# Two norms in one pass before the second layer, and routers that transpose rows in place with two buffers

### Which function is being tuned?

```python
def _layernorm(x, eps=1e-05):
    m = jnp.mean(x, -1, keepdims=True)
    v = jnp.var(x, -1, keepdims=True)
    return (x - m) / jnp.sqrt(v + eps)

def _ln(x, g, b):
    return (x - mean(x)) * jax.lax.rsqrt(var(x) + 1e-05) * g + b

def _L1_xattn_ref(xx, ...):
    x = _ln(xx, ln1_g, ln1_b)
    x = x + _mha(x, x, ...)          # 16 heads of 32, self-attention, then an ffn
    ...

def _L1_ffn_ref(x, w_g, c_fc, c_proj):
    logits = xt @ w_g                # 2048 x 256 by 256 x 8
    top_v, top_i = jax.lax.top_k(logits, 2)
    ...                              # ranks in each expert, experts, weighted sum
def _L3_ffn_ref(x, wg, w1, b1, w2, b2):
    gates = jax.nn.softmax(xt @ wg, axis=-1)
    expert_idx = jnp.argmax(gates, axis=-1)
    ...

x = x + _L1_xattn_ref(_layernorm(x), ctx_512, ...)   # a norm of a norm
x = x + _L1_ffn_ref(_layernorm(x), ...)
...
x = x + _L3_ffn_ref(_layernorm(x), ...)
```

### What was edited?

The first call of `layer_norm_rows` is gone. The second now reads the residual rows, and `norm_again` turns the reciprocal root of the first norm into the product of both norms' factors: the variance of the normed rows follows from the variance of the source. In the routers, TensorE transposes the rows where they lie, so VectorE has no part in the stage; `xT` has two buffers; the transposes of the next group are issued ahead of the multiplications of this one; the loops over the groups are unrolled; and the first transposes stand ahead of the wait for the weights.

```diff
-def copy_group(act, g, xT, psT, gains, turned, copied, xT_read, reads):
+def copy_group(act, g, xT, psT, gains, turned, copied, xT_read, reads, ring=1):
     for q in range(2):
         if q == 0 and xT_read is not None:
-            act.wait_ge(xT_read, after(g * reads))
+            act.wait_ge(xT_read, after((g - ring + 1) * reads))
...
-        layer_norm_rows(nc, k, k.x, y, None)
-        layer_norm_rows(nc, k, y, y, ("L1_xattn_ln1_g", "L1_xattn_ln1_b"), a)
+        layer_norm_rows(nc, k, k.x, y, ("L1_xattn_ln1_g", "L1_xattn_ln1_b"), a, twice=True)
...
+def norm_again(dve, step, norm):
+    rstd, var, dif, nw = (norm[:, 7 + j, :] for j in range(4))
+    step(dve.tensor_tensor(dif, rstd, rstd, ALU.mult))
+    step(dve.scalar_tensor_tensor(out=var, in0=var, scalar=-EPS, in1=dif, op0=ALU.add, op1=ALU.mult))
+    step(dve.tensor_scalar(var, var, EPS, None, ALU.add))
+    step(dve.tensor_scalar(nw.bitcast(I32), var.bitcast(I32), 1, None, ALU.logical_shift_right))
+    step(dve.tensor_scalar(dif.bitcast(I32), nw.bitcast(I32), -1.0, float(ROOT_SEED), ALU.mult, ALU.add))
+    for _ in range(NEWTON):
+        step(dve.scalar_tensor_tensor(out=nw, in0=dif, scalar=-0.5, in1=var, op0=ALU.mult, op1=ALU.mult))
+        step(dve.tensor_tensor(nw, nw, dif, ALU.mult))
+        step(dve.scalar_tensor_tensor(out=dif, in0=nw, scalar=1.5, in1=dif, op0=ALU.add, op1=ALU.mult))
+    step(dve.tensor_tensor(rstd, rstd, dif, ALU.mult))
...
                 row_norms(dve, step, src, norm, 0, T)
+                if twice:
+                    norm_again(dve, step, norm)
...
-        xn = sb("xn", [P, GT, D])
-        xT = sb("xT", [P, KD, GN])
+        xT = sb("xT", [P, 2, KD, GN])
...
-            @block.vector
-            def _(dve):
-                with dve.Fori(0, G) as g:
-                    normalise_group(dve, g, xn, rows, None, turned, normed)
-
             @block.scalar
             def _(act):
-                with act.Fori(0, G) as g:
-                    copy_group(act, g, [xT], psT, [None], turned, copied, logits_ready, GT)
+                for g in range(G):
+                    copy_group(act, g, [xT[:, g % 2]], psT, [None], turned, copied,
+                               logits_ready if g >= 2 else None, GT, ring=2)

             @block.tensor
             def _(pe):
-                pe.wait_ge(w_loaded, after(16))
-                with pe.Fori(0, G) as g:
-                    turn_group(pe, g, k, xn, psT, normed, turned, copied, 1)
-                    pe.wait_ge(copied, after((g + 1) * 2))
+                def turn(g):
+                    pe.wait_ge(copied, after(2 * g))
                     for u in range(GT):
                         for c in range(KD):
-                            mm = pe.matmul(k.ps[:, 2, bass.ds((g * GT + u) * E, E)], xT[:, c, u * P:(u + 1) * P],
+                            m = pe.transpose(psT[:, u // 2, (u % 2 * KD + c) * P:(u % 2 * KD + c + 1) * P],
+                                             rows[:, g * GT + u, c * P:(c + 1) * P], k.ident[:, :])
+                        m.then_inc(turned, 1)
+
+                turn(0)
+                pe.wait_ge(w_loaded, after(16))
+                for g in range(G):
+                    pe.wait_ge(copied, after((g + 1) * 2))
+                    if g + 1 < G:
+                        turn(g + 1)
+                    for u in range(GT):
+                        for c in range(KD):
+                            mm = pe.matmul(k.ps[:, 2, (g * GT + u) * E:(g * GT + u + 1) * E], xT[:, g % 2, c, u * P:(u + 1) * P],
                                            wgs[:, c, :], start=(c == 0), stop=(c == KD - 1))
                         mm.then_inc(logits_ready, 1)
```

More of the change, by code:

```diff
@@ L1387, in _, with layer_norm_rows @@
             dve.tensor_tensor(k.x[:, :, :], k.x[:, :, :], rows[:, :, :], ALU.add)
-def layer_norm_rows(nc, k, src, dst, gain, a=None, keep=None):
+def norm_again(dve, step, norm):
[10 more added lines that the diff above has]
+    step(dve.tensor_tensor(rstd, rstd, dif, ALU.mult))
+def layer_norm_rows(nc, k, src, dst, gain, a=None, keep=None, twice=False):
     with ExitStack() as held:
@@ L2223, in route @@
         wgs = sb("wgs", [P, KD, E])
-        xn = sb("xn", [P, GT, D])
-        xT = sb("xT", [P, KD, GN])
+        xT = sb("xT", [P, 2, KD, GN])
         psT = k.ps[:, 0:2, :]
-        with stage(nc, "w_loaded", "normed", "turned", "copied", "logits_ready", "zeroed", "filled") as (
-                block, w_loaded, normed, turned, copied, logits_ready, zeroed, filled):
+        with stage(nc, "w_loaded", "turned", "copied", "logits_ready", "zeroed", "filled") as (
+                block, w_loaded, turned, copied, logits_ready, zeroed, filled):
             @block.gpsimd
```

### Where does the old version spend its time?

How to read it: one execution, slowest core, us unless ns; L and a number is a source line. 1 busy time by engine, 2 the same in 40 slices (tenths; PEclk the granted TensorE clock), 3 DMA queues, 4 the chain that set the end, 5 groups by cost and what they waited for, 6 DMA issues and landing times. The chain is left out here.

```text
span 3668.2 us, 52708 instructions
## 1 busy us (share of the span) xinstructions
PE 2816.7 (77%) x16078; PEld 2309.8 (63%) x16078; DVE 2214.5 (60%) x4620; ACT 1282.8 (35%) x2563; POOL 712.6 (19%) x921
## 2 busy tenths in 40 slices
PE   6975979999997589762888387889698799786363
PEld 4842468888886458662888365458674498555363
DVE  4646468888876656651676465865466754653364
ACT  1410257776752123210332023545223453211231
POOL 1011011221231011203332301221101211100443
PEclk7987989999998789885889688999899999895677
DMA  0010022222210000012321201000000000100332
GB/s 31 5 47 25 18 58 57 57 57 57 57 31 25 9 6 8 25 58 93 109 77 52 63 3 58 1 12 0 31 1 18 1 1 6 48 3 26 127 107 76
DMA packets 70762, 141.50 MB, mean 39 GB/s; under 512 B 11889, under 2 KB 44649, under 8 KB 69481
## 3 DMA queue, kind: packets, MB, share of 16 engines
q1 hardware_dynamic: 66025, 127.31, 11.5%
q0 software_dynamic: 4608, 12.59, 1.1%
HBM read 81.08 MB, written 25.17 MB: 29 GB/s over the span
## 5 line engine op out<-in xcount | busy, mean ns | idle before, releaser
L299 PE MATMUL ps<-w2h,hh 128*128 128x256 f32 x896 | 272.7, 304 | 90.2 <-DVE hl L293 63.4
L1304 DVE TENSOR_REDUCE neg<-ps 128x1 f32<-128x1024 f32 x256 | 313.0, 1223 | 22.2 <-PE ps L1217 19.8
L299 PE MATMUL ps<-xh,w1h 128*128 128x512 f32 (+2 forms) x704 | 260.5, 370 | 80.5 <-ACT hw L2510 26.0
L1269 ACT ACTIVATE pr<-ps,neg 128x1024 f32<-128x1024 f32 x256 | 285.2, 1114 | 97.2 <-DVE neg L1304 96.6
L1244 PE MATMUL ps<-V,pT 128*128 (+1 forms) x2304 | 287.1, 271 | 4.2 <-ACT pT L1278 4.2
L1244 PEld LDWEIGHTS ps<-V,pT 128*128 128x128 f32 x2304 | 286.1, 197 | 6.4 <-ACT pT L1278 5.0
L300 PE MATMUL ps<-w2l,hh 128*128 128x256 f32 x896 | 263.0, 294 | 0.0
L301 PE MATMUL ps<-w2h,hl 128*128 128x256 f32 x896 | 262.5, 293 | 0.0
L300 PE MATMUL ps<-xl,w1h 128*128 128x512 f32 (+2 forms) x704 | 254.3, 361 | 0.0
L301 PE MATMUL ps<-xh,w1l 128*128 128x512 f32 (+2 forms) x704 | 252.9, 359 | 0.0
L299 PEld LDWEIGHTS ps<-w2h,hh 128*128 128x128 f32 x896 | 182.0, 203 | 104.3 <-issue 96.6
(11 more groups left out here) (332 smaller groups left out, 6410.5 us busy)
## 6 DMA issues: line engine op xcount, KB each, us to landing
qst<-parts SPq DMA_DIRECT2D x128, 128.0 KB, 2.4
kst<-parts SPq DMA_DIRECT2D x128, 128.0 KB, 2.4
w1s<-in_L_ffn_c_fc SPq DMA_DIRECT2D x8, 1024.0 KB, 5.9
w2s<-in_L_ffn_c_proj SPq DMA_DIRECT2D x8, 1024.0 KB, 8.8
w1s<-in_L_ffn_w SPq DMA_DIRECT2D x8, 1024.0 KB, 7.0
w2s<-in_L_ffn_w SPq DMA_DIRECT2D x8, 1024.0 KB, 9.5
sent<-zeros SPq DMA_DIRECT2D x7, 1024.0 KB, 6.7
xs<-sent SPq DMA_DIRECT2D x8, 640.0 KB, 3.9
```

Source lines behind the costliest of these rows:

```text
L299: pe.matmul(out, lh, rh, start=start, stop=False)
L1269: act.activation(pr[:, n % 4, :], k.ps[:, 2 * (n % 2):2 * (n % 2) + 2, :].rearrange("p a n -> p (a n)"), ACT.Exp, bias=neg[:, n % 2:n % 2 ...
L1304: dve.tensor_reduce(neg[:, n % 2:n % 2 + 1], k.ps[:, 2 * (n % 2):2 * (n % 2) + 2, :], AX.XY, ALU.max, negate=True).then_inc(max_done, 1)
```

### How long did it take before?

| what | value |
|---|---|
| time, median of 3 runs | 3672.36 us (3669.99 to 3673.28) |
| the profiled execution | 3669.99 us, span 3668.2 us, mean granted TensorE clock 0.858 |
| busy over the span | PE 2816.7 us, DVE 2214.5 us, ACT 1282.8 us, POOL 712.6 us |
| 329 to 374 us: the opening of the second layer | PE 0.03 us busy, DVE 39.84 us; granted clock 0.53 |
| 384 to 394 us: the projections after it | PE 10.00 us busy; granted clock 1.00 |
| 1633 to 1659 us: logits of the first router | PE 21.68 us busy, DVE 3.90, ACT 4.78; granted clock 0.50 |
| 3368 to 3393 us: logits of the second router | PE 21.68 us busy; granted clock 0.50 |
| weights of a router, issue of the load | 1631.33 and 3365.93 us; 1.8 to 2.1 us to landing |
| VectorE's first copy in a router's stage | starts at 1631.67 and 3366.26 us |
| first router: fill with zeros (5 MB) | DMA busy from about 1632.5 to 1647.5 us |
| first operation of the stage after the logits | 1659.57 and 3393.86 us |

### What happened to the run time?

The edit saved 0.63% of the run time.

| | before | after |
|---|---|---|
| time, median of 6 runs | 3672.82 us (3669.99 to 3676.95) | 3649.68 us (3646.91 to 3653.24) |
| profiled execution | 3669.99 us, span 3668.2, mean granted clock 0.858 | 3648.93 us, span 3647.0, clock 0.861 |
| busy: PE, DVE | 2816.7, 2214.5 us | 2810.6, 2193.4 us |

The ratio is 0.9937, with a 95% interval from 0.9924 to 0.9949: 23.1 us less. The forecast was 3651.5 us; the terms that it added up came to 20.6 us less.

The account below looks back on a forecast made before the run. The prediction held that one engine sets each barrier-separated stage, VectorE the norms and TensorE the routers' logits. Its terms gave 3672.4 - 11.6 - 9.0 = 3651.8 us; it forecast 3651.5 us, between 3645 and 3656.

Parts of the forecast that it names:

- The norms' term: Second layer's norms, VectorE alone: 14.72 us go, 15 chained small steps of 3.15 us come, net 11.6 us off.
- The routers' logits: Logits stage of each router, set by TensorE: 4.5 us off each, 9.0 us for both.
- The start: Start of each router's logits: TensorE can begin near 1631.7 instead of 1633.77 us, 2.1 us earlier.
- The work in the loop: Groups of the logits loop: work stays at 1.95 us of transposes and 3.43 us of multiplications per group.
- three waits of 0.79 us for ScalarE's copies: Logits loop: next transposes fill the wait for ScalarE's copy, so three of four waits go, 2.4 us per router.
- The reason for the start: Start of the logits: TensorE's first transposes wait until the weights have landed, not for the rows; 2.1 us.
- The copies inside the loop: Logits loop: VectorE's copies were hidden but for the first, so no separate saving was counted for them.
- a rise within the logits: Routers: denser multiplications raise the clock from 0.50, up to some 5 us more off each; chance one in eight.
- The feared fall of the mean clock: Shifted stages: mean clock lower by 0.01 over 2817 us of TensorE work, costing about 33 us, giving 3685 us.

### Why the time came out as it did

**The main cause.** TensorE now works through the routers' logits almost without waiting, and VectorE takes the statistics and passes over the rows of the second layer's norms once where it did so twice. Each of these stages is set by that one engine and ends in a barrier, so the time came off the whole. The norm of a norm as one pass is 11.6 us of it: from the first statistics to the pass with gain and bias it is 11.75 us where it was 23.34, and with this part alone the kernel took 3667.20 us against 3675.99. Each router's logits stage is 5.6 us shorter (22.65 and 22.33 us where it was 28.24 and 27.93), of which 2.1 to 2.4 us are the earlier start and the rest the loop; and the counting of the tokens behind it is 1.5 us shorter (12.82 and 5.61 us where it was 14.36 and 7.11). With the routers alone changed the kernel took 3659.70 us against 3675.99. All these places shrink by 25.8 us in the profiled executions, and the medians by 23.1 (ratio 0.9937, interval 0.9924 to 0.9949).

**The norms' term was right.** The forecast took 14.72 us away, a pass, a barrier, statistics and one chain, and added 15 chained steps of 0.21 us, 3.15 in all. It measured 3.13 and 11.59 net. VectorE alone works there, so every microsecond reached the next stage.

**The routers' logits were undersized, 4.5 us each where 5.6 went.** The start was about right: 2.1 us forecast, 2.39 and 2.08 measured. The work in the loop was the mis-sized term. The forecast took off only three waits of 0.79 us for ScalarE's copies, 2.4 us in all, and left the work of a group at 1.95 us of transposes and 3.43 of multiplications, 5.38. The period measured 5.01. Both figures came from groups that stand beside a wait: 1.95 us is the busy time of transposes that end in one, and 3.43 us runs from the start of multiplications that begin behind one. In the kernel after, with no wait on either side, the multiplications begin 1.74 us after the transposes, and the next transposes 3.27 us after the multiplications. Everything behind the start went from 25.80 to 22.60 us in the first router and from 25.81 to 22.29 in the second, 3.2 and 3.5 us less.

**The reason for the start was half wrong.** The forecast had the first transposes wait for the weights and not for the rows. The rows' copies held them as well. With the wait for the weights put ahead of the transposes again, TensorE started 1.82 us after the issue of the load; with VectorE's copies kept and no wait for the weights, 2.11 us; with neither, 0.05. The two waits ran side by side, and neither could be taken away alone for a gain of 2.1 us: the longer is the copy. In the trace of before, the row of TensorE's first transposes names VectorE's copy as what released it, and the forecast passed over that. The copies of that stage, with a GpSimd memset beside them:

```profile
1631.65 1.80 POOL L2231 MEMSET zeros<- 128x2048 f32 x1 [118.75 <-POOLq L58]
1631.67 2.53 DVE L206 COPY xn<-rows 128x256 f32 x4 [1.34 <-PEq L58]
```

**The copies inside the loop were hidden, as forecast.** With VectorE's copies kept, the period of a group stayed at 5.01 us. What the loop gained needs the order and the second buffer together: with the transposes behind the multiplications again the period was 6.06 us, and with the early transposes but one buffer 6.42, since ScalarE could then copy only after the multiplications had read the last group.

**What the sum left out.** TensorE's products that count the tokens of each expert, behind the logits, shrank from 14.36 to 12.82 us and from 7.11 to 5.61, 3.0 us together, as the granted clock rose from 0.50 within them (0.83 over the last three microseconds in the first router, 0.65 from 3381.0 to 3383.5 us in the second). The forecast gave one chance in eight to a rise within the logits, from a row of 21.68 us busy in 26, which it told as 25. None came there (0.50 throughout, at 20.5 us busy of 22); it came one stage later, a place to which the forecast gave no term.

**The total is nearer than its terms, and that is luck.** The terms missed 2.2 us of the logits and all 3.0 us of the counting: 20.6 us forecast, 25.8 measured in these places. The medians differ by 23.1, since other stretches went the other way. The 1683 us between the first router's first scatter and the second router's load are the same code, and took 1683.09 us before and 1687.22 after. With the norms alone changed they took 1690.48 and with the routers alone 1690.18, so no single part of the change is needed for the longer time. The code ahead of the norms, where nothing had been changed yet, took 330.06 to 334.20 us over eight profiled executions, so such stretches vary by themselves. But there is one trace of the kernel before, its middle stretch is the shortest of the eight (the others took 1686.88 to 1690.80), and it is the fastest of that kernel's six executions. Whether the change makes the middle stretch a little longer is not shown. The feared fall of the mean clock did not come: 0.861 against 0.858, and taking 22.8 us at 0.50 out of 3668.2 at 0.858 already gives 0.860.

**What stays open.** What starts the rise of the clock was not settled. How densely TensorE worked in the logits is ruled out as the sole cause: with the transposes behind the multiplications again, and so less dense, the counting was short in both routers (12.91 and 5.69 us), and with the wait for the weights ahead of the transposes, and as dense as in the kernel after, it was long in both (14.36 and 7.11). Nor is it the norms' change: with the routers alone changed the counting took 9.52 and 5.62 us. Where TensorE started within 0.05 us of the opening of the logits stage the counting was short in seven of eight stages; where it started 1.8 us or more later it was long in all eight. That is a pattern of one execution each, and not a shown cause. The Trainium skill, "TensorE: Matmul & The Clock Gate", section "What's actually happening", says that the activity monitor runs freely and isn't reset by the kernel, so that the moment of a rise may differ from run to run. The two different outcomes with one buffer for the turned rows, 12.51 us in the first router and 7.11 in the second, would be in line with that, but no run here shows it.

### What carries over to other kernels?

Where a stage belongs to one engine and ends in a barrier, rows of the timeline can add up to a tenth of a microsecond, as in the norms (11.6 us forecast, 11.59 measured). But take the cost of work that will run back to back from the starts of work that already does, not from groups that stand beside a wait. Before a wait is taken off the path, look for the one that runs beside it: here the weights and the copy each held the start for about 2 us, and only taking both away freed it. Check the releaser that the trace names for the row. Early issue into a pipeline needs the buffer that lets its consumer run too: with one buffer the reordered loop was slower (6.42 us) than the old one (6.17).

### What did the runs show of the hardware?

- VectorE's first copy in the router's stage took 1.93 us in the kernel before, and the longest copy 1.62 us in each of two other kernels with these copies, where the median copy of the same 128 x 256 took 0.29. A GpSimd memset of 1.80 us ran at that time: in the kernel before it runs from 1631.65 to 1633.45, and the copy starts 0.02 us after it and ends at 1633.60. The Trainium skill, "SBUF — State Buffer", section "Who interferes with whom", says that a copy of VectorE can need the ports that it shares with GpSimd, and that whoever has them keeps them for the whole instruction. By that, the trace agrees; no run here had the copies without the memset.
- At a granted clock of 0.50 TensorE was busy for 20.53 of 22 us in the logits and the clock did not rise. In the same kernel it rose within the products behind them (0.83 from 1658 to 1661 us); in the kernel before it did not (0.50 over 15 us with 14.25 busy).
- A long stretch with the same code took 1683.09 to 1690.80 us over eight profiled executions of eight kernels. The 7.7 us between them are a third of what this change brought.
